# A graph kernel's node one-hot and dst one-hot come in five pieces each, and gathers are let go from tile 10 on

## The diff under test

`node_of_dst` and `dst_of_node` are each written by five instructions of 128x640 elements in place of one of 128x3200. The pieces of the first come behind tiles 6 (one), 7 and 8 (two each), those of the second behind tiles 14 and 15 (two each) and 16 (one, then `slope`). The ten pieces of `spread`, two behind each of tiles 8 to 12 before, come four behind tile 9 and two behind each of tiles 10, 11 and 12. The first gather of a chunk waits for ten finished tiles of the pace's stage, not 18, and the others follow one tile each as before.

```diff
-                  7: ["node_hot"], 8: ["spread"] * 2, 9: ["spread"] * 2, 10: ["spread"] * 2, ...
-                  13: ["dst_rel"], 14: ["dst_hot"], 15: ["slope"], 17: ["window"], ...
+        ... 6: ["parts", "node_hot"],
+                  7: ["node_hot"] * 2, 8: ["node_hot"] * 2, 9: ["spread"] * 4, 10: ["spread"] * 2, ...
+                  13: ["dst_rel"], 14: ["dst_hot"] * 2, 15: ["dst_hot"] * 2, 16: ["dst_hot", "slope"], 17: ["window"], ...
-        A_STEPS, B_STEPS = 4, 14 + HLV * FIVES
+        A_STEPS, B_STEPS = 2 + 2 * FIVES, 14 + HLV * FIVES
...
-            AHEAD, GROUP = 18, 1
+            AHEAD, GROUP = 10, 1
...
-                    v.tensor_scalar(node_of_dst[:, :, :], rel_all[:, b, :, :], row_f[:, 0:1], None, ALU.is_equal).then_inc(node_hot_ready, 1)
+                    ins = v.tensor_scalar(node_of_dst[:, five, :], rel_all[:, b, five, :], row_f[:, 0:1], None, ALU.is_equal)
+                    if at == FIVES - 1:
+                        ins.then_inc(node_hot_ready, 1)
+                    else:
+                        step(ins)
...
-                    v.tensor_tensor(dst_of_node[:, b, :, :].rearrange("p j (n t) -> p j n t", t=2),
-                                    bc(col_h[:, 0:WIN].rearrange("p (n t) -> p n t", t=2), 1, J),
-                                    bc(dst_rel2[:, :, :], 2, WIN // 2), ALU.is_equal).then_inc(dst_hot_ready, 1)
+                    ins = v.tensor_tensor(dst_of_node[:, b, five, :].rearrange("p j (n t) -> p j n t", t=2),
+                                          bc(col_h[:, 0:WIN].rearrange("p (n t) -> p n t", t=2), 1, 5),
+                                          bc(dst_rel2[:, five, :], 2, WIN // 2), ALU.is_equal)
```

More of the change, by code:

```diff
@@ L256, in gnn_kernel @@
         SUM_AT, ROWS_AT = 7, 8
-        PIECES = {0: ["x_of_dst"], 1: ["diff"], 2: ["pay"], 3: ["scale"], 4: ["scaled"], 5: ["left"], 6: ["parts"],
-                  7: ["node_hot"], 8: ["spread"] * 2, 9: ["spread"] * 2, 10: ["spread"] * 2, 11: ["spread"] * 2, 12: ["spread"] * 2,
-                  13: ["dst_rel"], 14: ["dst_hot"], 15: ["slope"], 17: ["window"], 19: ["attr_left"], 21: ["attr_parts"]}
+        PIECES = {0: ["x_of_dst"], 1: ["diff"], 2: ["pay"], 3: ["scale"], 4: ["scaled"], 5: ["left"], 6: ["parts", "node_hot"],
+                  7: ["node_hot"] * 2, 8: ["node_hot"] * 2, 9: ["spread"] * 4, 10: ["spread"] * 2, 11: ["spread"] * 2, 12: ["spread"] * 2,
+                  13: ["dst_rel"], 14: ["dst_hot"] * 2, 15: ["dst_hot"] * 2, 16: ["dst_hot", "slope"], 17: ["window"], 19: ["attr_left"], 21: ["attr_parts"]}
         FIRST_HALF = ["node_hot", "dst_rel", "dst_hot", "slope", "attr_left", "attr_parts"]
         FIVES = J // 5
-        A_STEPS, B_STEPS = 4, 14 + HLV * FIVES
+        A_STEPS, B_STEPS = 2 + 2 * FIVES, 14 + HLV * FIVES
         NSTEP = A_STEPS + B_STEPS
@@ L783, in begin @@
                 if piece == "node_hot":
-                    dve.wait_ge(rel_loaded[b], k * 16 + 16)
-                    if not (isinstance(m, int) and m == 0):
-                        dve.wait_ge(x_dst_ready, m)
-                    v.tensor_scalar(node_of_dst[:, :, :], rel_all[:, b, :, :], row_f[:, 0:1], None, ALU.is_equal).then_inc(node_hot_ready, 1)
+                    at = done.setdefault(piece, 0)
+                    done[piece] += 1
+                    five = slice(at * 5, at * 5 + 5)
+                    if at == 0:
+                        dve.wait_ge(rel_loaded[b], k * 16 + 16)
+                        if not (isinstance(m, int) and m == 0):
+                            dve.wait_ge(x_dst_ready, m)
+                    ins = v.tensor_scalar(node_of_dst[:, five, :], rel_all[:, b, five, :], row_f[:, 0:1], None, ALU.is_equal)
[3 more added lines that the diff above has]
+                        step(ins)
                 if piece == "dst_rel":
@@ L793, in begin @@
                 if piece == "dst_hot":
-                    dve.wait_ge(dve_step, base_step + done["rel"])
-                    v.tensor_tensor(dst_of_node[:, b, :, :].rearrange("p j (n t) -> p j n t", t=2),
-                                    bc(col_h[:, 0:WIN].rearrange("p (n t) -> p n t", t=2), 1, J),
-                                    bc(dst_rel2[:, :, :], 2, WIN // 2), ALU.is_equal).then_inc(dst_hot_ready, 1)
+                    at = done.setdefault(piece, 0)
+                    done[piece] += 1
+                    five = slice(at * 5, at * 5 + 5)
+                    if at == 0:
+                        dve.wait_ge(dve_step, base_step + done["rel"])
+                    ins = v.tensor_tensor(dst_of_node[:, b, five, :].rearrange("p j (n t) -> p j n t", t=2),
+                                          bc(col_h[:, 0:WIN].rearrange("p (n t) -> p n t", t=2), 1, 5),
+                                          bc(dst_rel2[:, five, :], 2, WIN // 2), ALU.is_equal)
+                    if at == FIVES - 1:
+                        ins.then_inc(dst_hot_ready, 1)
+                    else:
+                        step(ins)
                 if piece == "slope":
```

## What the kernel has to compute

```python
dx = jnp.maximum(edge_attr[:, 0], EPS)
inv_dx = 1.0 / dx
slope_e = edge_attr[:, 1] * inv_dx
diff = (u[dst] - u[src]) * inv_dx[:, None]
d1 = segment_sum(diff, dst) - segment_sum(diff, src)
S = segment_sum(broadcast(slope_e), dst)
u_next = u - dt_c * (u * d1 + g * S)
# x = layernorm(x + u_next), then
# x = layernorm(x + segment_sum(edge_attr_16, dst) / count)
```

## The kernel as it stood

| | value |
|---|---|
| median of three runs | 4833.64 us |
| profiled execution: its time, its span | 4829.03 us, 4827.2 us |
| granted TensorE clock, mean | 0.993 |
| busy: TensorE matmuls | 4498.0 us (93%) |
| busy: VectorE | 3886.6 us (81%) |
| busy: GpSimd | 3745.0 us (78%) |
| busy: ScalarE | 716.2 us (15%) |
| gathers (L368), GpSimd | 3125, 1197 ns mean; 956.5 us idle before them |
| `node_of_dst` (L787), VectorE | 125, 1115 ns mean |
| `dst_of_node` (L795), VectorE | 125, 1814 ns mean |
| `spread` (L753), VectorE | 1250, 480 ns mean |
| `hi_hot` (L817), VectorE | 3125, 688 ns mean |

### Its profile

One profiled execution on the slowest core, in us unless ns is written; L12 is line 12 of the kernel. 1 busy time (PEld: TensorE's weight loads), 2 busy tenths in 40 slices (PEclk: granted clock), 3 DMA queues, 4 the chain that ended last, 5 costly groups with the idle time before them and its releaser, 6 DMA issues. The chain is left out here.

```text
span 4827.2 us, 98240 instructions
## 1 busy us (share of the span) xinstructions
PE 4498.0 (93%) x31379; PEld 2691.8 (56%) x31380; DVE 3886.6 (81%) x8206; ACT 716.2 (15%) x764; POOL 3745.0 (78%) x3133
## 2 busy tenths in 40 slices
PE   4999999999999999999999999999999999999996
PEld 2555555555555555555555555555555555555554
DVE  6888788887888878887788878888788887888786
ACT  2111111111111111111111111111111111111110
POOL 7787778777877778777787777877787877778770
PEclk9999999999999999999999999999999999999998
DMA  3111111111111111111111111111111111111110
GB/s 95 33 37 37 33 33 32 35 39 33 33 33 39 35 33 33 33 41 33 33 33 33 41 33 33 32 36 38 33 33 32 40 34 33 33 33 41 33 15 7
DMA packets 212186, 168.11 MB, mean 35 GB/s; under 512 B 126538, under 2 KB 195662, under 8 KB 211912
## 3 DMA queue, kind: packets, MB, share of 16 engines
q1 hardware_dynamic: 111734, 139.99, 9.1%
q0 software_dynamic: 100000, 25.80, 7.3%
q10 hardware_dynamic: 428, 2.01, 0.1%
HBM read 164.74 MB, written 2.81 MB: 35 GB/s over the span
## 5 line engine op out<-in xcount | busy, mean ns | idle before, releaser
L551 PE MATMUL ps_src<-hi_hot,spread 128*128 128x391 bf16 x25000 | 4322.2, 329 | 228.6 <-DVE hi_hot L817 228.1
L368 POOL DMA_INDIRECT x_src<-in_x_dram,src_i x3125 | 3740.0, 1197 | 956.5 <-issue 725.4
L551 PEld LDWEIGHTS ps_src<-hi_hot,spread 128*128 128x128 f16 x25000 | 2193.7, 97 | 1801.0 <-DVE hi_hot L817 325.6
L817 DVE TENSOR_SCALAR hi_hot<-col_h,hi_f,scale 128x1564 bf16<-128x1564 f16 x3125 | 2088.3, 688 | 14.5 <-PE ps_src L551 14.4
L710 DVE TENSOR_TENSOR x_dst<-x_dst,x_src 128x400 f32<-128x400 f32 x125 | 72.4, 579 | 800.7 <-DMA x_src<-in_x_dram,src_i 800.5
L493 PE MATMUL ps_x<-xwin,node_of_dst 128*128 128x48 bf16 x3125 | 574.9, 187 | 8.3 <-DMA xwin<-xparts_d 8.3
L753 DVE TENSOR_TENSOR spread<-lo_rows,halves 128x640 f16<-128x640 f16 x1250 | 551.4, 480 | 1.7 <-ACT lo_rows L437 1.1
L493 PEld LDWEIGHTS ps_x<-xwin,node_of_dst 128*128 128x128 bf16 x3125 | 298.9, 97 | 225.5 <-issue 8.9
L437 ACT COPY lo_rows<-lo_hot 128x3200 f16<-128x3200 f16 x125 | 355.7, 2846 | 0.0
L431 ACT CAST parts<-pay 128x425 bf16<-128x425 f32 x125 | 72.7, 581 | 1804.9 <-DVE pay L713 1804.9
L446 ACT CAST parts<-left 128x400 bf16<-128x400 f32 x125 | 71.7, 574 | 1489.1 <-DVE left L807 1489.1
(11 more groups left out here) (108 smaller groups left out, 950.4 us busy)
## 6 DMA issues: line engine op xcount, KB each, us to landing
rel_all<-rel_d SPq DMA_DIRECT2D x125, 800.0 KB
x_src<-in_x_dram,src_i POOLq DMA_INDIRECT x3125
a<-in_edge_attr_dram SPq DMA_DIRECT2D x125, 200.0 KB
a<-in_edge_attr_dram SPq DMA_DIRECT2D x125, 25.0 KB
src_i<-in_src_dram SPq DMA_DIRECT2D x125, 12.5 KB, 1.7
dst_i<-in_dst_dram SPq DMA_DIRECT2D x125, 12.5 KB
xwin<-xparts_d SPq DMA_DIRECT2D x125, 12.0 KB, 1.7
dst_sum<-in_dst_dram SPq DMA_DIRECT2D x1, 1562.5 KB
```

What stands on the lines that cost most here:

```text
L368: nc.gpsimd.indirect_dma_start(x_src[:, b, j * F:(j + 1) * F], None, x[:, :], bass.IndirectOffsetOnAxis(ap=src_i[:, b, j:j + 1], axis=0)). ...
L551: last = nc.tensor.matmul(ps_src[:, q, 0:HB], spread[:, b, j, k, :, :].rearrange("p l f -> p (l f)"), hi_hot[:, slot(b, j), q * HB:(q + 1) ...
L817: v.tensor_scalar(hi_hot[:, slot(b, j), :], col_h[:, :], hi_f[:, b, j:j + 1], scale[:, b, j:j + 1], ALU.is_equal, ALU.mult).then_inc(hi_ho ...
```

## Timing with the edit

The edit cost 2.3% of the run time.

The kernel became slower: 4939.16 us (4934.29 to 4943.78, 8 runs) against 4829.74 us for the kernel before, timed beside it (8 runs). The ratio is 1.0229, 95% interval 1.0218 to 1.0240. A chunk of 25 gathers goes from 37.62 to 38.52 us (in the timeline after, from the gather at 2004.06 to the one at 2042.58).

A forecast was written before the change was run, and what follows sets the result against it. It took GpSimd's gathers to bound the kernel. Its terms summed to 0.2 to 1.2 us won a chunk, likeliest 0.85, times 124 or 105 us off 4833, giving 4728 us, between 4630 and 4840.

The forecast's parts named there:

- GpSimd bounds the kernel: GpSimd's 3125 gathers, 1197 ns each with 0.3 us between, fill 37.4 us of each 37.6 us chunk.
- one-input instructions do not hold gathers up, so the node split wins GpSimd nothing: Splitting one-input `node_of_dst` wins GpSimd nothing and costs VectorE some 0.7 us a chunk, which its idle 6.4 us carries.
- The dst split turns 2.0 us of delay into 0.4: Gathers beside two-input `dst_of_node`: splitting it should turn 2.0 us of delay into about 0.4.
- Four `spread` in a row give back 1.0 to 1.7 us, two freed tiles return 0.3: Regrouped `spread`: four in a row, 1.75 us, lose 1.0 to 1.7 us; two tiles without `spread` regain 0.3.
- The earlier pace does nothing: Gathers already start about six tiles after their pace; an earlier one matters only once GpSimd runs ahead of TensorE.
- The way to the slower side: Four `spread` and a dst pair stop gathers, TensorE starves near tile 17: 0.3 us more a chunk; slower, chance 0.16.

## Afterwards

### Why the prediction was wrong

**GpSimd bounds the kernel: right.** The prediction had the gathers, one behind the other on GpSimd, set the length of a chunk. In seven kernels of 4737 to 5046 us span, the span less the gathers' busy time is the same within 3 us:

| kernel | span | gathers busy | difference | VectorE busy |
|---|---|---|---|---|
| before | 4827.2 | 3740.0 | 1087.2 | 3886.6 |
| the change | 4938.1 | 3851.3 | 1086.8 | 3991.3 |
| dst split alone | 4736.9 | 3648.8 | 1088.1 | 3934.6 |
| node split alone, `spread` moved | 5045.9 | 3956.8 | 1089.1 | 3949.5 |
| change, with the pace of before | 4942.7 | 3854.1 | 1088.6 | 3994.0 |
| change, first node piece off tile 6 | 4802.1 | 3715.0 | 1087.1 | 4005.8 |
| change, tile 7's pair moved to tile 8 | 4925.0 | 3838.7 | 1086.3 | 3991.7 |

VectorE's busy time, which grew by 104.7 us with the change and so looks like the cause, does not order these kernels: the highest of all, 4005.8, belongs to one that is faster than before.

**The main cause: "one-input instructions do not hold gathers up, so the node split wins GpSimd nothing" and costs it nothing. Here the prediction failed.** It was read from `hi_hot`, beside which a gather takes 0.94 us, and carried over to `node_of_dst`. Node pieces do hold gathers. Split alone, with `spread` regrouped, they made the kernel 4.6% slower (5043.72 us). The single piece right behind `halves` and `parts`, the two-input instructions of tile 6, is the costly one: moved to tile 8 it takes the kernel from 4939.16 to 4804.18 us, 135 us for 125 instructions of 0.38 us. The gather that these two already held to 2.39 us takes 3.19, because the first piece prolongs the hold and the pair of node pieces behind tile 7 then catches it once more; with no pair there it took 2.60. The next gather was also moved beside the next pair (1.58 us, where it took 1.32). The trace of the kernel before already had the sign. VectorE's timeline and then GpSimd's:

```profile
2003.49 1.12 DVE L787 TENSOR_SCALAR node_of_dst<-rel_all,row_f 128x3200 bf16<-128x3200 f16 x1
```

```profile
2001.40 2.39 POOL L368 DMA_INDIRECT x_src<-in_x_dram,src_i  x1 [0.30 <-PE ps_src L551]
2004.09 1.32 POOL L368 DMA_INDIRECT x_src<-in_x_dram,src_i  x1 [0.30 <-PE ps_src L551]
```

The gather of 2004.09 ends at 2005.41, 0.80 behind the one-hot's end at 2004.61: the same distance as behind `dst_of_node`. The prediction knew that distance and did not try it on this row.

The trace of the kernel before had the second hold too. In 7 of the 122 chunks of the kernel before where that gather met `parts`, it took 3.26 us and ended 0.12 behind `node_of_dst`, as in this one:

```profile
1326.21 1.05 DVE L787 TENSOR_SCALAR node_of_dst<-rel_all,row_f 128x3200 bf16<-128x3200 f16 x1
1324.12 3.26 POOL L368 DMA_INDIRECT x_src<-in_x_dram,src_i  x1 [0.30 <-PE ps_src L551]
```

Nor is `hi_hot` of another kind: what the prediction took for the form was the moment of its start. Beside 96 gathers of the changed kernel VectorE ran only `hi_hot`, and one that had begun 0.15 to 0.55 us ahead of the gather; all 96 ended 0.81 or 0.82 us behind that `hi_hot` and took up to 1.35 us, 21 us more in all than at 0.94. The kernel before has 6 such gathers. Where `hi_hot` began with the gather, within 0.14 us of its start, 150 of 152 took 0.94 or 0.95 us. First a held one, from the kernel after, then a free one, from the kernel before:

```profile
448.29 0.69 DVE L833 TENSOR_SCALAR hi_hot<-col_h,hi_f,scale 128x1564 bf16<-128x1564 f16 x1 [0.92 <-issue]
448.53 1.26 POOL L368 DMA_INDIRECT x_src<-in_x_dram,src_i  x1 [0.30 <-PE ps_src L551]
```

```profile
2025.65 0.68 DVE L817 TENSOR_SCALAR hi_hot<-col_h,hi_f,scale 128x1564 bf16<-128x1564 f16 x1
2025.53 0.94 POOL L368 DMA_INDIRECT x_src<-in_x_dram,src_i  x1 [0.30 <-issue]
```

The Trainium skill, "SBUF — State Buffer", section "Who interferes with whom", says that `tensor_scalar` in a two-port mode contends with GpSimd, and that of the two whoever comes second waits for the whole instruction. The node pieces and `hi_hot` agree where VectorE came first: a gather that met the second node pair ended 0.81 us after it. Where the gather came first, VectorE lost little: `node_of_dst` took 1.12 us beside a gather that it did not catch and 1.05 beside one that it did, so it waited some 0.07 us and not for the whole of a gather.

**"The dst split turns 2.0 us of delay into 0.4": right in kind, mis-sized.** Split alone it made the kernel 4736.19 us, ratio 0.9823, a gain of 0.7 us a chunk by the gathers' mean (1197 to 1168 ns, times 25) and not 1.6. A gather starts 0.30 us ahead of the first pair, is held by all of it and takes 2.01 us in place of 2.94. The forecast 0.4 us is about 0.16, the delay beside a pair of `spread`, for each pair; 0.16 fits the second pair alone (1.10 us), and the first cost 1.07.

**"Four `spread` in a row give back 1.0 to 1.7 us, two freed tiles return 0.3": about right, just under the low end.** The four cost 0.97 us. `spread` costs gathers 1.45 us a chunk in place of 0.80, +0.65, where +0.7 to +1.4 was summed.

**"The earlier pace does nothing": right.** 4938.49 us with the pace of before, 4939.16 with the earlier one.

**The way to the slower side** (four `spread` and an unlucky dst pair, with TensorE starving near tile 17, 4870 us) was not what came. The dst pieces gained; the loss came from the node pieces, which the sum had at zero for GpSimd.

The prediction's own terms, 1.6 us won on dst less 0.7 to 1.4 for `spread`, give 0.2 to 0.9 us a chunk and not the 0.2 to 1.2 that it wrote, so its 0.85 stood at their upper end. The sum of 0.85 us won a chunk became 0.9 lost: about 1.06 from the node pieces and the hold of tile 6 that they prolong (0 forecast) and 0.65 from `spread`, less 0.9 from the dst pieces (1.6 forecast), with 0.12 from the rest, in one chunk's timeline. Open stays what decides the second hold. A node pair that starts about 0.5 us after the gather is let go by a node piece caught it in all 123 chunks of the changed kernel, and never in the 122 of the kernel with the first piece moved away, where `parts` let it go (2.40 us); the whole `node_of_dst`, at the same distance from `parts`, caught it in 7 of 122.

### What to carry to other kernels

When indirect gathers bound a kernel, check for each VectorE instruction whether gathers end a fixed time after it (0.8 us here), and look at every start, not at one row: the same one-hot held a gather when it had begun 0.15 to 0.55 us ahead of it and left it alone when both began together, so a harmless row does not clear a form. Splitting an instruction helped where gathers could get through between the pieces (`dst_of_node`, 87 us); a piece put right behind an instruction that already held a gather lengthened the hold (135 us). When the bound is a stream of fixed pieces, check a theory by the difference between span and that stream's busy time over several kernels.

### What the runs showed of the hardware

- A gather took 0.94 us alone. It ended about 0.8 us (0.72 to 0.83) behind two-input instructions of 0.57 to 1.82 us and one-input node one-hots of 0.38 to 1.26 us, and also behind a `hi_hot` of 0.69 us that had begun 0.24 us before it (1.26 us). A `hi_hot` that began 0.12 us after it left it at 0.94 us.
- A gather can be held twice, and then ends 0.12 us behind the second instruction: 3.19 us where a node pair starts 0.60 us after the start of the `hi_hot` that follows a node piece, 2.60 without the pair. `spread`, a two-input instruction that starts 0.52 us after the pair before it let a gather go, did not hold it again (1.10 us).
- The Trainium skill, "SBUF — State Buffer", the same section, has an instruction with two SBUF inputs contend with GpSimd work that reads SBUF, but infers that `tensor_tensor` does not stop descriptor generation. Here gathers, which take their rows from `src_i`, stood still behind `dst_of_node` for its whole 1.82 us (2.94 us): for them the first holds, and the measurement decides.
